# Two attention layers and two feed-forward layers on one core: keys and values of the second attention projected for all batches during the gated join

**Profiler page.** How to read it: one execution, slowest core, us unless ns; L and a number is a source line. 1 busy time by engine, 2 the same in 40 slices (tenths; PEclk the granted TensorE clock), 3 DMA queues, 4 the chain that set the end, 5 groups by cost and what they waited for, 6 DMA issues and landing times.

```text
span 826.5 us, 16255 instructions
## 1 busy us (share of the span) xinstructions
PE 639.6 (77%) x5592; PEld 488.6 (59%) x5593; DVE 536.2 (65%) x1171; ACT 412.8 (50%) x645; POOL 196.2 (24%) x205
## 2 busy tenths in 40 slices
PE   4488879866999800597789889898898695369996
PEld 4467767653444300486557667666776473269995
DVE  8778777567446999555447777768677653535553
ACT  7468776644339967232435555464555442012221
POOL 2453848000007960000010110100100000036662
PEclk9689999996999955699769999999999887579999
DMA  8820000000000000002900000000000022023330
GB/s 227 234 31 2 3 2 2 3 1 1 0 0 0 0 0 0 1 0 85 358 15 14 2 14 11 3 13 0 0 0 25 30 98 77 25 71 102 101 99 24
DMA packets 28662, 34.58 MB, mean 42 GB/s; under 512 B 6131, under 2 KB 23797, under 8 KB 28485
## 3 DMA queue, kind: packets, MB, share of 16 engines
q1 hardware_dynamic: 25668, 25.79, 10.3%
q0 software_dynamic: 2944, 8.13, 3.3%
HBM read 25.72 MB, written 7.47 MB: 40 GB/s over the span
## 4 chain that ended last, share of the span: by engine, by line
PE 54%; DVE 27%; ACT 9%; issue 7%; DVEq 1%; POOL 1%; DMA 0%; ACTq 0%; POOLq 0%
PE PS L1961 6%; PE PS L1996 5%; PE PS L2203 5%; PE PS L2213 5%; PE PS L2035 4%; DVE negm L1572 4%; PE PS L2117 3%; PE PS L1838 3%; PE PS L2103 2%; PE PS L2091 2%; PE PS L2105 2%; DVE arena L1389 2%; PE PS L2065 2%; DVE neg L1233 2%; PE PS L1901 2%
## 5 line engine op out<-in xcount | busy, mean ns | idle before, releaser
L1572 DVE TENSOR_REDUCE negm<-PS 128x2 f32<-128x512 f32 x128 | 86.5, 685 | 15.0 <-PE PS L2091 14.6
L1961 PE MATMUL PS<-zT,wspace 128*128 (+1 forms) x192 | 84.3, 601 | 2.8 <-DVE zT L1370 2.8
L643 POOL TENSOR_SCALAR sig<-sig 128x512 f32<-128x512 f32 x24 | 47.6, 1982 | 112.4 <-ACT sig L939 110.6
L1029 ACT ACTIVATE pt_more<-PS 128x512 f32<-128x512 f32 x64 | 38.2, 597 | 61.2 <-PE PS L2105 60.2
L2103 PE MATMUL PS<-arena 96*128 96x256 bf16 x256 | 65.6, 282 | 2.3 <-ACT sig L1029 1.8
L1961 PEld LDWEIGHTS PS<-zT,wspace 128*128 128x128 f32 x192 | 37.0, 194 | 48.9 <-issue 40.0
L2105 PE MATMUL PS<-sig,select_row 96*128 96x256 bf16 x256 | 65.4, 281 | 0.0
L2091 PE MATMUL PS<-arena 96*128 96x256 bf16 x256 | 50.5, 281 | 11.0 <-DVE negm L1572 8.9
L1233 DVE TENSOR_REDUCE neg<-PS 128x4 f32<-128x512 f32 x64 | 43.9, 686 | 21.1 <-PE PS L1858 20.8
L849 ACT ACTIVATE sig<-PS 128x512 f32<-128x512 f32 x64 | 38.4, 600 | 36.9 <-PE PS L1890 36.9
L662 POOL CAST zT<-wspace 128x1536 bf16<-128x1536 f32 x7 | 10.3, 1466 | 191.0 <-DVE wspace L1519 191.0
(11 more groups left out here) (297 smaller groups left out, 1624.9 us busy)
## 6 DMA issues: line engine op xcount, KB each, us to landing
arena<-in_L_ffn_W_dram SPq DMA_DIRECT2D x2, 4096.0 KB, 21.7
zT<-in_ctx_dram SPq DMA_DIRECT2D x4, 512.0 KB, 8.7
X<-in_x_dram SPq DMA_DIRECT2D x4, 512.0 KB, 9.1
rows_zx<-X SPq DMA_DIRECT2D x4, 512.0 KB, 3.7
rows_zx<-zT SPq DMA_DIRECT2D x4, 512.0 KB, 3.0
arena<-work SPq DMA_DIRECT2D x4, 400.0 KB
sig<-in_ctx_dram SPq DMA_DIRECT2D x4, 256.0 KB, 2.7
work<-in_ctx_dram SPq DMA_DIRECT2D x4, 256.0 KB, 2.8
```

The costliest lines, as they stand in the source:

```text
L643: pool.tensor_scalar(sg, sg, 65535.0 / 65536.0, ROUND16, ALU.min, ALU.add).then_inc(n_ready, 1)
L1572: dve.tensor_reduce(negm[:, :, h], s_bank[h % 2], AX.X, ALU.max, negate=True).then_inc(max_done, 1)
L1961: ins = pe.matmul(PS[:, f, :], wT[:, k, P * f:P * f + P], zT[:, k, ds(cc * CH, CH)], start=(k == 0), stop=(k == KD - 1))
```

**Starting point.**

| what | value |
|---|---|
| time, median of 3 runs (lowest to highest) | 826.09 us (825.91 to 827.31) |
| profiled execution, its own time | 828.24 us |
| its span in the profile | 826.5 us |
| mean granted clock of TensorE | 0.892 |
| TensorE matmul busy | 639.6 us, 77% of the span |
| VectorE busy | 536.2 us, 65% |
| ScalarE busy | 412.8 us, 50% |
| GpSimd busy | 196.2 us, 24% |
| chain that ended last | PE 54%, DVE 27%, ACT 9%, issue 7% |

**Task.**

```python
# x, ctx_1024: (8, 256, 256) f32; gate and up weights (768, 256), down (256, 768); attention weights (256, 256)
x = x + _L0_xattn_ref(_layernorm(x), ctx_1024, ctx_1024)         # mixes 16 heads within each row
x = x + _L0_ffn_ref(_layernorm(x), w_gate, w_up, w_down)
x = x + _L1_xattn_ref(_layernorm(x), ctx_1024, ctx_1024, Wq, bq, Wk, bk, Wv, bv, Wo, bo, 0)
x = x + _L1_ffn_ref(_layernorm(x), W1, b1, W2, b2, Wr, br)       # 8 experts, one per row

def _L0_ffn_ref(x, w_gate, w_up, w_down):   # act_qdq: round to 16 bits by the largest absolute value of the whole tensor
    x = act_qdq(x)
    up = act_qdq(x @ lpbq_dequant(w_up).T)
    gate = act_qdq(x @ lpbq_dequant(w_gate).T)
    sig = fixed_qdq_u16(jax.nn.sigmoid(gate))   # clip(round(x * 65536), 0, 65535) / 65536
    gate = act_qdq(gate * sig)
    o = act_qdq(gate * up)
    return o @ lpbq_dequant(w_down).T

def _L1_xattn_ref(q, k, v, Wq, bq, Wk, bk, Wv, bv, Wo, bo, mask):   # 16 heads of 16 values
    Q = proj(q, Wq, bq)
    K = proj(k, Wk, bk)
    V = proj(v, Wv, bv)
    scores = jnp.einsum('bhqd,bhkd->bhqk', Q, K) / jnp.sqrt(jnp.float32(dk))
    attn = jax.nn.softmax(scores, axis=-1)
    out = jnp.einsum('bhqk,bhkd->bhqd', attn, V)
    return out.transpose(0, 2, 1, 3).reshape(B, S, D) @ Wo.T + bo
```

**Modification.** The context is loaded and turned a second time ahead of the down product, and keys and values of all eight batches are projected on TensorE between the up products and the down product, while VectorE and ScalarE do the join. ScalarE copies them, without bias, into the half of the arena that the up products leave free (up and gate products change places for that). In the rounds the steps "turn ctx", the key half of the projection and "values" are gone; GpSimd adds the key bias and the value bias, and keys are split and turned ahead of the queries. For batch 0 the split of the keys happens during the down product. GpSimd's step on the sigmoid becomes two passes (add, then subtract the rounding constant), and the clip at 65535/65536 moves to VectorE's gating instruction. The load of W2 now waits until the keys and values are used up.

```diff
--- before.py
+++ after.py
@@ -125,8 +125,8 @@
         qs = sb("qs", [P, 16])
         arena = sb("arena", [P, 2 * KF * N])
-        U = arena[:, 0:KF * N].rearrange("p (f n) -> p f n", f=KF)
-        G = arena[:, KF * N:2 * KF * N].rearrange("p (f n) -> p f n", f=KF)
+        G = arena[:, 0:KF * N].rearrange("p (f n) -> p f n", f=KF)
+        U = arena[:, KF * N:2 * KF * N].rearrange("p (f n) -> p f n", f=KF)
...
+        k_biased, v_biased = sem("k_biased"), sem("v_biased")
+        KV0 = KF * N + 2 * N
+        def key_rows(par, half):
+            at = KV0 + 4 * S * HP * 2 * par
+            at = slice(at + 512 * half, at + 512 * half + 512) if isinstance(half, int) else ds(at + half * 512, 512)
+            return arena[:, at].rearrange("p (h d) -> p h d", h=HP)
+        def value_rows(par, half):
+            at = KV0 + 4 * S * HP * (2 * par + 1)
+            at = slice(at + 512 * half, at + 512 * half + 512) if isinstance(half, int) else ds(at + half * 512, 512)
+            return arena[:, at].rearrange("p (h d) -> p h d", h=HP)
...
@@ -417,13 +435,12 @@
-        PLAN = {1: ("turn z", "turn ctx"), 3: ("project 0", "project 1"), 5: ("back 0", "back 1"),
-                7: ("turn out", "values"), 8: ("output", "parts 0"), 9: ("parts 1",),
-                10: ("parts 2",), 11: ("parts 3", "parts 4"), 12: ("parts 5",), 13: ("parts 6",), 15: ("parts 7",)}
+        PLAN = {1: ("turn z",), 3: ("project",), 5: ("back 0", "back 1"), 6: ("parts 4",), 7: ("turn out", "parts 5"),
+                8: ("output",), 9: ("parts 6",), 10: ("parts 7",), 11: ("parts 0",), 12: ("parts 1",),
+                13: ("parts 2",), 15: ("parts 3",)}
         FINISH = ("back 0", "back 1", "turn out", "output")
-        FIRST = [step for h in PLAN for step in PLAN[h] if step not in FINISH]
-        BANK = {"turn z": 0, "turn ctx": 1, "project 0": 0, "project 1": 1, "back 0": 0, "back 1": 1, "values": 0,
-                "turn out": 1, "output": 0}
+        FIRST = ["parts 4", "parts 5", "parts 6", "parts 7", "turn z", "project", "parts 0", "parts 1", "parts 2", "parts 3"]
+        BANK = {"turn z": 0, "project": 1, "back 0": 0, "back 1": 1, "turn out": 1, "output": 0}
         BANK.update({f"parts {m}": 1 - m % 2 for m in range(8)})
...
@@ -637,50 +646,86 @@
             def sixteen(cc, f):
-                pool.wait_ge(sig_ready, cc * KF + f + 1)
+                u = cc * KF + f
+                pool.wait_ge(sig_ready, u + 1)
                 sg = sig[:, f % 3, :]
                 apart(pool)
-                pool.tensor_scalar(sg, sg, 65535.0 / 65536.0, ROUND16, ALU.min, ALU.add).then_inc(n_ready, 1)
+                pool.tensor_scalar(sg, sg, ROUND16, 1.0, ALU.add, ALU.mult).then_inc(pool_step, 1)
+                pool.wait_ge(pool_step, u + 1)
+                apart(pool)
+                pool.tensor_scalar(sg, sg, -ROUND16, 1.0, ALU.add, ALU.mult).then_inc(n_ready, 1)
             with pool.Fori(0, NCH) as cc:
                 for f in range(KF):
                     sixteen(cc, f)
+            steps = Steps(), Steps()
+            def add_key_bias(v, par, half):
+                rows_ = key_rows(par, half)
+                apart(pool)
+                pool.tensor_tensor(rows_, rows_, bqk[:, 1:2, :].broadcast_to((P, HP, D)), ALU.add).then_inc(k_biased, 1)
+            def key_high(v, par, half):
+                pool.wait_ge(k_biased, v + 1)
+                apart(pool)
+                pool.tensor_copy(parts(1, "high"), key_rows(par, half).rearrange("p h (j d) -> p (h j) d", d=HD).unsqueeze(2)
+                                 .broadcast_to((P, HP * H, 3, HD))).then_inc(k_high, 1)
+            def key_mid(v):
+                pool.wait_ge(rest_ready, 2 * v + 1)
+                apart(pool)
+                pool.tensor_copy(parts(1, "mid"), rest[:, 512:1024].rearrange("p (j d) -> p j d", d=HD)
+                                 .unsqueeze(2).broadcast_to((P, HP * H, 2, HD))).then_inc(k_mid, 1)
+            def place_values(v, par, half):
+                apart(pool)
+                pool.tensor_tensor(V[par][:, :, :, 0:HD], value_rows(par, half).rearrange("p k (h d) -> p k h d", h=H),
+                                   bvo[:, 0, :].rearrange("p (h d) -> p h d", h=H).unsqueeze(1)
+                                   .broadcast_to((P, HP, H, HD)), ALU.add).then_inc(v_biased, 1)
+            pool.wait_ge(b_in, 96)
+            pool.wait_ge(k_taken, B)
+            pool.wait_ge(v_taken, B)
+            add_key_bias(0, 0, 0)
+            pool.wait_ge(c_turned, B)
+            key_high(0, 0, 0)
+            key_mid(0)
             pool.wait_ge(x2_done, T)
             pool.memset(wspace[:, 2048:2048 + 2 * KD * H * VW], 0.0).then_inc(v_clear, 1)
             pool.wait_ge(v_clear, 1)
             for par in range(2):
                 pool.memset(V[par][:, :, :, HD:HD + 1], 1.0).then_inc(init_ready, 1)
-            steps = Steps(), Steps()
-            def key_parts(v):
-                pool.wait_ge(ev6, steps[0].now())
-                pool.wait_ge(ev7, steps[1].now())
-                apart(pool)
-                pool.tensor_copy(parts(1, "high"), qkf[:, 1].rearrange("p h (j d) -> p (h j) d", d=HD).unsqueeze(2)
-                                 .broadcast_to((P, HP * H, 3, HD))).then_inc(k_high, 1)
-                pool.wait_ge(rest_ready, 2 * v + 2)
-                apart(pool)
-                pool.tensor_copy(parts(1, "mid"), rest[:, 512:1024].rearrange("p (j d) -> p j d", d=HD)
-                                 .unsqueeze(2).broadcast_to((P, HP * H, 2, HD))).then_inc(k_mid, 1)
-            def round_(v, before=True, after=True):
+            pool.wait_ge(init_ready, 4)
+            place_values(0, 0, 0)
+            def round_(v, par, half, before=True, after=True):
                 for h in range(H):
+                    if after and h == 0:
+                        add_key_bias(v + 1, 1 - par, half)
+                        pool.wait_ge(ev6, steps[0].now())
+                        pool.wait_ge(ev7, steps[1].now())
+                        key_high(v + 1, 1 - par, half)
+                        key_mid(v + 1)
                     for step in planned(h, before, after):
                         steps[BANK[step]].next()
-                    if after and h == 4:
-                        key_parts(v + 1)
+                    if after and h == 7:
+                        if before:
+                            pool.wait_ge(pv_done, H * v)
+                        place_values(v + 1, 1 - par, half)
             for step in FIRST:
                 steps[BANK[step]].next()
-            round_(0, before=False)
+            round_(0, 0, 0, before=False)
             with pool.Fori(0, B // 2 - 1) as i:
                 for k in range(2):
                     steps[k].enter(i, 2 * PER[k])
-                round_(2 * i + 1)
-                round_(2 * i + 2)
+                round_(2 * i + 1, 1, i + 1)
...
+                round_(2 * i + 2, 0, i + 1)
                 for k in range(2):
                     steps[k].leave(B // 2 - 1)
@@ -743,25 +788,20 @@
                          zero[:].unsqueeze(1).broadcast_to((P, 2, D)))\
               .then_inc(zero_out, 16)
-            def load_ctx(b, par):
-                if not (isinstance(b, int) and b < 2):
-                    sp.wait_ge(pe7, ctx_turned(b - 2))
-                sp.dma_start(ct[par], ctx_dram[:, ds(HP * b, HP), :]).then_inc(ct_in[par], 16)
+            sp.wait_ge(back_done, 16)
+            sp.wait_ge(c_in[3], 16)
+            sp.dma_start(pt_more[:].rearrange("p v h d -> p (v h) d"), ctx_dram[:, 0:T // 2, :]).then_inc(c2_in[0], 16)
+            sp.wait_ge(mm_done, 2 * UNITS)
+            sp.dma_start(zflat[:, 0:2048].rearrange("p (t d) -> p t d", d=D), ctx_dram[:, T // 2:T, :])\
+              .then_inc(c2_in[1], 16)
...
-            load_ctx(0, 0)
-            load_ctx(1, 1)
             w1_dram = A["L1_ffn_W1"].rearrange("e (k p) f -> p (e k) f", p=P)
             w2_dram = A["L1_ffn_W2"].rearrange("e (k p) d -> p (e k) d", p=P)
             sp.dma_start(W1, w1_dram).then_inc(e_in, 16)
+            sp.wait_ge(rest_ready, 2 * B)
+            sp.wait_ge(v_biased, B)
             sp.dma_start(W2, w2_dram).then_inc(e_in, 16)
-            load_ctx(2, 0)
-            load_ctx(3, 1)
-            with sp.Fori(2, B // 2) as i:
...
@@ -951,9 +991,29 @@
                     up_step(cc, f, cc * KF + f)
             sigmoid(NCH - 1, KF - 1, UNITS - 1)
+            def take_ctx(v):
+                act.wait_ge(c_turned, v + 1)
+                wait(act, v_made, v - 3)
+                act.copy(ctxT[v % 4], PS[:, v % 2, :].rearrange("p (k n) -> p k n", k=KD)).then_inc(ct_copied, 1)
+            def take_keys(v):
+                u = 3 * (v // 2) + 1 + v % 2
+                act.wait_ge(up_ready, u // 3 * 2 + 2) if u % 3 < 2 else act.wait_ge(un_ready, u // 3 + 1)
+                act.wait_ge(k_made, v + 1)
```

(191 more changed lines are left out.)

7 lines of the change are left out of this document (1 added, 6 removed).

**Predicted.** The prediction took TensorE to set the pace of the attention rounds. From 826 us it summed -24.5 (rounds), -5 (down product to round 0), +8 (join) and -1 (up stage) to 803.5 us, range 794 to 814 us.

**Outcome.** Faster: a run takes 2.5% less time than it did.

The changed kernel takes 805.75 us (804.22 to 807.72, four executions) against 826.61 us on the same chip (825.91 to 827.31): a ratio of 0.9749, 95% interval 0.9733 to 0.9765, or 20.9 us less. The profiled execution has a span of 804.3 us against 826.5 us. One execution in this study was in a slower state than the others of its kernel, at a lower clock (831.15 against 814.55 to 818.47 us, with VectorE's additions put back), and the ratios leave it out.

What follows compares the result with a forecast made beforehand.

Steps and rivals of the forecast that it cites:

- The rounds: Attention rounds: work leaves TensorE and VectorE, not all of it comes back; 3.5 us for each of seven rounds, -24.5 us.
- 4.3 us less work for TensorE in a round: Attention rounds: half of 3.8 us projections, 1.9 us values and about 0.9 us context turning leave TensorE every round.
- TensorE sets the pace of the rounds: Attention rounds, 560 to 600 us: TensorE busy 35.6 of 40 us at full clock, VectorE 28.6, ScalarE 19.9.
- VectorE's removed instructions: Attention rounds: VectorE loses two instructions as well; no time was given for them.
- The join: Join: 35 us of moved TensorE work exceeds roughly 31 us; three batches left at its end; +10 us, less 2 us.
- a warm clock at the start of the down product: Down product, after the join: it starts with a warm clock, which takes 2 us off the join's cost.
- Between the down product and the first round: Down product to round 0: first key parts come early, one projection of 3.3 us and more is halved; -5 us.
- The up stage: Up stage: GpSimd's shorter passes gain only 1 us, since ScalarE and VectorE are nearly full too.
- the two passes: Up stage, GpSimd's sigmoid step: two passes of about 0.7 us each instead of one of 1.98 us.
- The rival of the prediction: Up stage: each sigmoid pass takes 1.98 us, 24 units GpSimd-bound, +46 us, about 850 us; chance of slower 0.06.

**Why the prediction was right, and where its steps missed.**

The prediction was 803.5 us with a range of 794 to 814 us; 805.75 us was measured against 826.61 us before. The main cause is the one that it named: work that TensorE and VectorE did in every attention round is gone from the rounds, and the attention takes 18.9 us less from its first row maximum to its last. Repeating 3.8 us of TensorE's work in each round of the changed kernel, with nothing more for any other engine, took the time to 831.28 us. But the terms of the sum were off by up to 6 us each, and that they cancelled is luck.

**The rounds: -24.5 us predicted, -18.9 us measured.** The prediction took 3.5 us for each of seven rounds. It counted 4.3 us less work for TensorE in a round; in the traces TensorE's busy time went from 29.47 to 25.74 us, 3.7 us less, as its 0.9 us for turning the context was the time of two turns. A steady round went from 32.8 us (mean of five steady ones before) to 29.6 us where the granted clock stayed at 1.00, which is 3.1 us. The step that failed is that it left the clock at the full level, as it was before the change in the steady rounds.
Nor is the saving spread over seven rounds. Half of it lies between the first row maximum and the first addition of a batch's output to x, a stretch that went from 55.3 to 45.8 us; the five steady rounds give the other 9.5 us. The windows of this stretch, before and after:

```profile
412.30:467.60 55.30, 48.14 (x386) 36.53 (x385) 34.95 (x71) 25.75 (x40) 5.01 (x4) 0.88 0.05 15
409.00:454.80 45.80, 38.74 (x361) 28.28 (x360) 34.70 (x67) 25.20 (x39) 9.87 (x8) 0.93 0.01 2
```

Before the change much of it ran at the low level of the clock (0.71 on average from 412.3 to 436 us). The eight matmuls that project the values took 3.4 us there, against 1.9 us in a steady round, so taking them out saved more. The sum has no term for this, and it hides how little the steady rounds gave.

**TensorE sets the pace of the rounds: half right.** 3.8 us more of TensorE's work cost 3.8 us a round at the full clock. But 1.4 us more of VectorE's work cost 1.5 us a round, also at the full clock (31.1 against 29.6 us), and 10 to 13 us in all (the rest of it mostly in the first and last rounds), though VectorE was busy for only 25.0 of 31.1 us. A round is one chain that goes back and forth between the two engines, and TensorE's busy share of 0.89 hid that. VectorE's removed instructions, to which the prediction gave one short sentence and no time, are likely a real part of the gain. The two prices, 3.8 and 1.5 us, add up to more than the 3.1 us that the change saved a round, so either they overlap or the new round has a cost of its own. One candidate is in the trace: at the start of a round VectorE's normalisation of the next batch runs beside a cast of GpSimd that the change moved there and takes 1.63 us for its two instructions instead of 0.72 us, and the turn behind it waits 0.7 us. The timeline of the changed kernel, around 468 us:

```profile
467.97 1.46 POOL L675 CAST zT<-arena 128x1536 bf16 x1 [20.73 <-DVE arena L548]
468.27 1.63 DVE L1601 TENSOR_SCALAR wspace<-X,mean,rstd 128x256 f32 x2
```

and of the kernel before, around 479 us:

```profile
479.48 0.72 DVE L1506 TENSOR_SCALAR wspace<-X,mean,rstd 128x256 f32 x2
```

The Trainium skill, "GPSIMD Engine Reference", section 1, Specifications, lists the SBUF interfaces of GpSimd as shared with VectorE, which these two lines agree with. Moving GpSimd's work was not tried, so how much of a round hangs on it stays open.

**The join: +10 us less 2 us predicted, +7.3 us less 0.8 us measured.** The prediction had ScalarE's copies tied to the join's steps, so that projections would be left on TensorE ahead of the matmul that spreads the join's maximum. This mechanism was right. TensorE had four batches left at 320 us (the prediction said three), and they took 16.5 us. With half of these matmuls left out the stage took 32.65 us, as before the change, and the kernel 800.58 us. The size is less sure: with the same join, but other rounds behind it, another trace has 37.7 us instead of 40.0 us, or +5.0 us. The gain from a warm clock at the start of the down product was put at 2 us. The product went from 44.0 to 43.2 us, but in two traces with the same join it took 44.5 and 44.6 us, and 44.6 us with half of the projections, so this gain is not shown. Some of the total then hangs on where the clock fell in a single execution.

**Between the down product and the first round: -5 us predicted, -2.8 us measured** (28.0 to 25.2 us, from the end of the down product to the first row maximum). The split of the keys left the chain, but the four steps that turn them entered it ahead of "turn z": VectorE and ScalarE, which have to copy what is turned, are busy with the norm's statistics. "Turn z" began 9.0 us after the down product instead of 4.9 us. Some 1.7 us of this are two small instructions of the norm that took 0.89 and 1.20 us, where the kernel before has 0.18 us for each. They ran beside GpSimd's addition of the value bias and of a key bias:

```profile
387.01 0.89 DVE tmp L1218
...
387.92 1.20 DVE tmp L1220
```

The prediction had kept the later half of the gain and left out this delay.

**The up stage: -1 us predicted, -6.1 us measured.** This was the largest gain that it missed. It priced the two passes about rightly (0.7 us each, 0.64 and 0.85 us measured) against one of 1.98 us, and then gave nearly all of it away by calling ScalarE and VectorE nearly full too. ScalarE's three instructions of a unit have means that add up to 2.1 us and VectorE's to 2.2 us, but a unit took 2.0 us: instructions that follow each other on one engine overlap in the trace (one of VectorE's reductions starts at 271.51 us with 0.67 us, and the next at 272.11 us), so these means must not be added to judge a bound of a few per cent. The lines to read were these two of the kernel before (255 to 305 us, busy and mean ns, then idle before):

```profile
L643 POOL TENSOR_SCALAR sig<-sig 128x512 f32<-128x512 f32 x23 | 45.6, 1984 | 1.8
L1389 DVE SCALAR_TENSOR_TENSOR arena<-sig,work 128x512 f32 (+1 forms) x24 | 20.4, 852 | 2.9 <-POOL sig L643 2.8
```

GpSimd's passes followed each other without a gap except for one of 1.8 us, and VectorE's gating waited for nothing but them (2.8 us). With the two passes and the moved clip alone in the kernel before, the stage took 51.0 instead of 57.1 us, and the kernel 820.95 us. VectorE's gating got shorter by the same edit, from a mean of 852 to 704 ns; whether the gain comes from GpSimd's passes alone or in part from there was not tried. The rival of the prediction, that a pass takes 1.98 us whatever its operations, is refuted: the passes with an add and a multiply took 0.64 and 0.85 us.

Against the measured stages the sum has these errors: 5.1 us of gain too little in the up stage, 5.6 us too much in the rounds, 2.2 us too much ahead of them, and 1.5 us of cost too much in the join and its clock. That they cancelled almost fully is luck: the sum said -22.5 us, the two profiled executions differ by 22.2 us, and the medians by 20.9 us.

**What to carry to other kernels.**

When work is taken out of a stage in which TensorE alternates with another engine, look at what its idle stretches become: if the granted clock falls there, as it did in four of five rounds here, part of the gain is lost, and a little useful or repeated work in the gaps may get it back. Work that moves into a stage where TensorE idles is not free if the result that ends the stage has to pass TensorE behind it; its price is the part that is left when the stage's own work is done. And where a round is a chain through two engines, price each engine's removed instructions by putting them back one engine at a time.

**What the runs showed of the hardware.**

- One GpSimd tensor_scalar pass with min and add over 128 x 512 f32 took 1.98 us. Two passes with add and multiply took 0.64 and 0.85 us, 1.5 us together, so that two passes were faster than one. The first pass came right behind a ScalarE result, the second had 0.15 us of semaphore wait ahead of it (3.7 us in 24).
- In four of five steady rounds the granted clock fell to 0.50 although no wait of TensorE ahead of the fall was longer than 0.93 us. With 1.3 us more of work in each round it stayed at 1.00 in all five. Without the added work, and with half of the projections in the join ahead of them, two of five such rounds had a fall.
- At the start of the join the keys and values of one batch took TensorE 6.19 us for 16 records, at a granted clock of 0.56; at 325 us those of another took 3.46 us, at 1.00.
- VectorE's two normalising instructions took 1.63 us beside a GpSimd cast and 0.72 us without it; two small ones of 128 x 16 took 0.89 and 1.20 us beside GpSimd's additions and 0.18 us each without them.
